# Units of four tiles and single tiles taken in turn, as two streams with buffers of their own

### Which function is being tuned?

```python
vals = jnp.where(valid[..., None], x[:, None, :, :], big)
sv = jnp.sort(vals, axis=2)                  # neighbours sorted, per channel
m = valid.sum(-1)                            # number of neighbours, differs by node
for tau, wt in zip([0.25, 0.5, 0.75], [0.25, 0.5, 0.25]):
    pos = jnp.clip(tau * (mf - 1.0), 0.0)
    ...
    q = gather(lo) * (1.0 - frac) + gather(hi) * frac
    agg = agg + wt * q
```

### What does the change do?

The two pipelines become two streams, `q` (units of four) and `s` (single tiles), each with keys, neighbour lists, half buffers, weights, results and semaphores of its own; the sort's two work buffers stay shared. Every engine runs one loop of rounds: in round u it takes unit u of stream q, if there is one, and then unit u of stream s. The loop has one body for all levels: which level's code a unit needs is found by a chain of comparisons of u with the levels' ends (on DVE once for the search and once for the sort, on POOL once). A level may now have no units, a unit of four is made only of four counted tiles (the last such level keeps at least one), and level 48 moves behind 64 in the order of single tiles. POOL loads the next keys ahead of a unit's gathers and no longer behind its store.

```diff
-FLOW = ((48, 1), (128, 1), (256, 4), (64, 1), (40, 1), (32, 1), (24, 1), (20, 1), (16, 1), (12, 1), (10, 1), (8, 1))
+FLOW = ((128, 1), (256, 4), (64, 1), (48, 1), (40, 1), (32, 1), (24, 1), (20, 1), (16, 1), (12, 1), (10, 1), (8, 1))
...
+                done(v.tensor_copy(part[:], order_i[:]),
+                     v.tensor_scalar(quads_i[:], total_i[:, QUADS], TOGETHER.bit_length() - 1, None,
+                                     ALU.logical_shift_right),
...
+                done(v.tensor_scalar(four[:, QUADS], quads_i[:], float(TOGETHER), None, ALU.mult),
...
-                done(v.tensor_scalar(quads_i[:], quads_i[:], TOGETHER.bit_length() - 1, None, ALU.logical_shift_right))
-                done(v.tensor_scalar(four[:, QUADS], quads_i[:], float(TOGETHER), float(TOGETHER), ALU.mult, ALU.max))
-                done(v.tensor_tensor(total[:, QUADS], total[:, QUADS], four[:, QUADS], ALU.subtract),
+                done(v.tensor_tensor(four[:], four[:], least_four[:], ALU.max))
+                done(v.tensor_tensor(total[:, flow], total[:, flow], four[:, flow], ALU.subtract),
                      v.tensor_tensor_scan(quads_end[:], ones[:, 0:NL], four[:], 0.0, ALU.mult, ALU.add),
...
+                done(v.tensor_tensor(total[:, flow], total[:, flow], least[:, flow], ALU.max))
...
+        @dataclass
+        class Stream:
+            name: str
+            together: int
+            levels: tuple
+            most_cap: int
+            end_at: int
+            def place(self):
...
+                self.nbr = [csb(f"nbr_{self.name}{h}", [P, together * self.half], I32) for h in "ab"]
+                self.gathering = [csb(f"gathering_{self.name}{h}", [P, min(together * self.half * C, FLOW_FLOATS // 2)],
+                                      F32) for h in "ab"]
...
+                 self.weights_wanted, self.weights_ready, self.go_a, self.go_b, self.begun_a, self.begun_b,
+                 self.gathered_a, self.gathered_b, self.agg_ready, self.agg_begun, self.agg_stored) = (
...
+        quads = Stream("q", TOGETHER, tuple(range(QUADS.start, QUADS.stop)), Q_CAP, AT_QUADS).place()
+        singles = Stream("s", 1, tuple(range(len(FLOW))), MAX_FLOW, 0).place()
+        STREAMS = (quads, singles)
...
-        PIPELINES = ((TOGETHER, QUAD_LEVELS), (1, list(range(len(FLOW)))))
...
+        def by_level(eng, levels, ends, u, body):
+            if len(levels) == 1:
+                body(levels[0])
+                return
+            with eng.If(u < ends[0]):
+                body(levels[0])
+                eng.nop()
+            with eng.Else():
+                by_level(eng, levels[1:], ends[1:], u, body)
+                eng.nop()
+            eng.nop()
+        def each_round(eng, ends, unit):
+            rounds = eng.value_load(tiles_of[0:1, AT_ROUNDS:AT_END], min_val=1, max_val=MOST_TILES)
+            def both(u):
+                for stream in STREAMS:
+                    with eng.If(u < ends[stream.name][-1]):
+                        unit(stream, u)
+                        eng.nop()
+                    with eng.Else():
+                        eng.nop()
+                    eng.nop()
+            for_tiles(eng, MOST_TILES, rounds, both, False)
...
+                ends = {st.name: load_ends(act, st)[-1:] for st in STREAMS}
+                for st in STREAMS:
+                    take_ids(st, 0)
+                for st in STREAMS:
+                    keys_are_in(st)
...
+                each_round(act, ends, unit)
...
+                def unit(st, u):
+                    get(pool, st.go_a)
+                    load_keys(st)
+                    begin(st.gathered_a, st.begun_a)
+                    def gather(level):
                         cap, groups = FLOW[level]
                         width, half = C // groups, first_half(cap)
                         rows_of = x1_rows.rearrange("n (g c) -> (n g) c", g=groups)
-                        def unit(_, cap=cap, width=width, half=half, rows_of=rows_of):
-                            get(pool, go_a)
-                            begin(gathered_a, begun_a)
-                            gather_rows(gather_half[0], nbr_half[0], half, together, width, rows_of, gathered_a)
-                            get(pool, go_b)
-                            begin(gathered_b, begun_b)
-                            gather_rows(gather_half[1], nbr_half[1], cap - half, together, width, rows_of, gathered_b)
-                            store_agg(together)
-                            load_keys(together)
-                        for_tiles(pool, most_units(together, level), count_units(pool, together, level), unit, False)
-                    store_agg(together)
+                        gather_rows(st, 0, half, width, rows_of, st.gathered_a)
+                        get(pool, st.go_b)
+                        begin(st.gathered_b, st.begun_b)
+                        gather_rows(st, 1, cap - half, width, rows_of, st.gathered_b)
+                    by_level(pool, st.levels, ends[st.name], u, gather)
+                    store_agg(st)
+                for st in STREAMS:
+                    load_keys(st)
+                each_round(pool, ends, unit)
...
-                def find_neighbours(level, together):
+                def find_neighbours(st, level):
...
-                def unit(level, together, following):
+                        done(*[v.tensor_scalar(st.nbr_next[:, at:at + high - low], found[:, low:high], float(-groups),
...
+                def hand_over(st, part):
+                    n = st.together * st.half
+                    return v.tensor_copy(st.nbr[part][:], st.nbr_next[:, part * n:(part + 1) * n])
...
-                    if following is not None:
-                        find_neighbours(following, together)
-                    else:
-                        get(dve, keys_ready)
-                        dve.sem_inc(keys_free, 1)
...
-                                                                (begun_b, gathered_b, go_b))):
...
-                        to_pool = [hand_over(following, together, part)] if following is not None else []
-                        done(*to_pool, *emit_stage(v, gather_half[part], slots[0], width, k, *mine, [], src_from=low))
-                        if following is not None:
-                            dve.sem_inc(go, 1)
+                        done(hand_over(st, part),
+                             *emit_stage(v, st.gathering[part], slots[0], width, k, *mine, [], src_from=low))
+                        dve.sem_inc(go, 1)
...
+                def find(st, u):
+                    get(dve, st.keys_ready)
+                    with dve.If(u < ends[st.name][-1]):
+                        by_level(dve, st.levels, ends[st.name], u, lambda level: find_neighbours(st, level))
+                        dve.nop()
+                    with dve.Else():
+                        dve.nop()
+                    dve.sem_inc(st.keys_free, 1)
+                def unit(st, u):
+                    find(st, u + 1)
+                    by_level(dve, st.levels, ends[st.name], u, lambda level: sort_and_sum(st, level))
+                    dve.sem_inc(st.weights_wanted, 1)
+                    dve.sem_inc(st.agg_ready, 1)
...
+                    dve.sem_inc(st.weights_wanted, 1)
+                    find(st, 0)
+                    done(hand_over(st, 0), hand_over(st, 1))
+                    dve.sem_inc(st.go_a, 1)
+                    dve.sem_inc(st.go_b, 1)
                     restart()
-                    for i, level in enumerate(levels):
-                        n = count_units(dve, together, level)
-                        if most_units(together, level) > 1:
-                            for_tiles(dve, most_units(together, level) - 1, n - 1,
-                                      lambda _: unit(level, together, level), False)
-                        unit(level, together, levels[i + 1] if i + 1 < len(levels) else None)
-                    get(dve, weights_wanted)
-                    get(dve, agg_begun)
-                    dve.wait_ge(agg_stored, 16 * together)
-                restart()
+                each_round(dve, ends, unit)
+                for st in STREAMS:
+                    get(dve, st.weights_wanted)
+                    get(dve, st.agg_begun)
+                    dve.wait_ge(st.agg_stored, 16 * st.together)
```

More of the change, by code:

```diff
@@ L1 @@
 from contextlib import ExitStack
+from dataclasses import dataclass
 import concourse.bass as bass
@@ L742, in bsem @@
                 return bctx.enter_context(nc.semaphore(name))
-            NL = len(LEVELS)
             AT_ONCE = 4
@@ L839, in done @@
                     dve.wait_ge(step, count[0])
-                done(v.memset(meta[:], 0.0), v.memset(four[:], 0.0),
+                done(v.memset(least[:], 0.0), v.memset(least_four[:], 0.0))
+                done(v.memset(meta[:], 0.0), v.memset(four[:], 0.0), v.memset(least[:, 0:1], 1.0),
```

(153 more changed lines are left out.)

143 lines of the change are left out of this document (68 added, 75 removed).

### What did one profiled run look like?

The page is one execution under the profiler, slowest core; times in us unless marked ns, Lnnn a source line. Parts: engine busy times, 40 slices in busy tenths (PEclk is TensorE's granted clock), DMA queues, the critical chain, the costliest instruction groups (busy, mean ns, idle before and its releaser), DMA issues. The chain is left out here.

```text
span 3563.9 us, 16569 instructions
## 1 busy us (share of the span) xinstructions
PE 670.1 (19%) x2604; PEld 313.1 (9%) x2604; DVE 2526.0 (71%) x3711; ACT 546.7 (15%) x1096; POOL 1937.0 (54%) x1623
## 2 busy tenths in 40 slices
PE   5777777743000000000000000000000000000008
PEld 2333333311000000000000000000000000000005
DVE  5777777777367557785636888980079998888865
ACT  3444555522000000001100000000000000000111
POOL 0000000000688777777775878987786665765651
PEclk8888888877555555555555555555555555555555
DMA  2222222010111111111121110000000010111113
GB/s 103 80 79 79 79 79 79 33 30 13 33 29 32 34 24 32 44 34 35 45 45 24 24 26 8 2 5 6 7 16 13 15 19 17 28 25 27 29 33 69
DMA packets 122901, 128.13 MB, mean 36 GB/s; under 512 B 76566, under 2 KB 80976, under 8 KB 122834
## 3 DMA queue, kind: packets, MB, share of 16 engines
q0 software_dynamic: 54704, 64.07, 8.9%
q1 hardware_dynamic: 68130, 63.46, 5.5%
HBM read 104.01 MB, written 23.73 MB: 36 GB/s over the span
## 5 line engine op out<-in xcount | busy, mean ns | idle before, releaser
L1172 POOL DMA_INDIRECT gathering_a<-x_rows,nbr_a x732 | 991.0, 1354 | 256.3 <-issue 250.2
L964 DVE TENSOR_TENSOR slots<-slots 128x512 f32<-128x512 f32 (+19 forms) x949 | 948.5, 1047 | 17.4
L1172 POOL DMA_INDIRECT gathering_b<-x_rows,nbr_b x706 | 728.5, 1032 | 218.2 <-issue 207.5
L512 PE MATMUL wide_ps<-slots,z 128*64 128x512 f32 x768 | 378.1, 644 | 110.9 <-DVEq L608 95.4
L498 POOL TENSOR_TENSOR rstd<-var,power 128x8 f32<-128x8 f32 x8 | 13.1, 1637 | 691.2 <-DVEq L711 691.2
L1070 PE MATMUL join_ps<-narrow_agg,ident 128*32 128x16 f32 x8 | 0.6, 216 | 1896.3 <-DVEq L1284 1896.3
L1235 DVE COPY nbr_b<-nbr_next 128x16 int32<-128x16 int32 (+11 forms) x33 | 6.3, 192 | 476.1 <-DMA gathering_b<-x_rows,nbr_b 472.6
L941 DVE MAX8 found<-keys 128x8 f32<-128x1024 f16 x198 | 243.1, 1228 | 119.2 <-remote 88.5
L1108 ACT COPY flow_record<-record_next 128x8 f32<-128x8 f32 (+1 forms) x33 | 6.8, 205 | 1862.5 <-DVEq L1290 1849.2
L1153 POOL DMA_INDIRECT keys<-key_rows,flow_ids x79 | 96.1, 1216 | 249.4 <-issue 159.5
L968 DVE COPY slots<-slots 128x512 f32<-128x512 f32 (+14 forms) x516 | 197.0, 422 | 0.0
(11 more groups left out here) (203 smaller groups left out, 1758.2 us busy)
## 6 DMA issues: line engine op xcount, KB each, us to landing
slots<-in_adj SPq DMA_DIRECT2D x8, 4096.0 KB, 12.9
key_rows<-key_out SPq DMA_DIRECT2D x8, 2048.0 KB, 7.0
gathering_a<-x_rows,nbr_a POOLq DMA_INDIRECT x732, 2.5
gathering_b<-x_rows,nbr_b POOLq DMA_INDIRECT x706, 2.5
x_sb<-in_x SPq DMA_DIRECT2D x8, 256.0 KB, 3.2
xT_sb<-in_xT SPq DMA_DIRECT2D x8, 256.0 KB, 3.8
x_rows<-x_sb SPq DMA_DIRECT2D x8, 256.0 KB, 2.6
slots<-x_rows SPq DMA_DIRECT2D x8, 256.0 KB, 5.1
```

Of the source, the lines that this page charges most:

```text
L512: mm = nc.tensor.matmul(wide_ps[0:C, bass.ts(g, 512)], z[:, j, :], adjT_sb[:, j, bass.ts(g, 512)], start=(j == 0), stop=(j == T - 1))
L964: ops.append(v.tensor_tensor(view(dst, window, to), view(src, window, -src_from), view(src, window, k - src_from), op))
L1172: pool.indirect_dma_start(buf[:, (k * together + j) * width:(k * together + j + 1) * width], None, rows_of, bass.IndirectOffsetOnAxis(ap=n ...
```

### How long did it take before?

| what | value |
|---|---|
| time, median of 3 | 3559.36 us (3559.22 to 3564.78) |
| the profiled execution's own time | 3565.88 us |
| its span in the trace | 3563.9 us |
| DVE busy | 2526.0 us, 71% |
| POOL busy | 1937.0 us, 54% |
| ACT busy, PE busy | 546.7 us, 670.1 us |
| indirect DMAs issued by POOL: gathers into half a, half b | 732 (mean 1354 ns), 706 (mean 1032 ns) |
| indirect DMAs issued by POOL: keys, result stores | 79 (mean 1216 ns), 74 (mean 1087 ns) |
| DVE copies within the sort | 516, 197.0 us |

### Faster or slower?

The kernel now needs 1.7% more time.

The changed kernel takes 3620.28 us (median of 4 runs, 3615.49 to 3626.76) against 3560.14 us of the kernel before on the same chip: a ratio of 1.0167, with a 95% interval of 1.0146 to 1.0189. It is slower by 60 us. The profiled execution has a span of 3613.5 us, 49.6 us more than the span of before.

What follows compares the result with a forecast made beforehand. POOL's issuing of indirect DMAs was taken to bound the quantile stage: 2296 - 6 (fewer key loads) + 100 (jumps) + 20 (end) = 2410 us, 46 us less than now, so 3513 us for the kernel, range 3430 to 3600 us.

Steps and rivals of the forecast that it cites:

- POOL's issuing bounds the stage, and interleaving can win its idle time: Quantile stage: POOL's indirect-DMA issuing needs about 2296 of 2456 us; most of the 160 us idle should go.
- 100 us for comparisons and jumps on POOL: POOL's way to each unit's level code: 3 us for each of about 33 units, little of it hidden.
- The end, rounds with single tiles alone, leaves POOL idle another 20 us: End of the quantile stage: some five rounds with single tiles alone add 20 us of POOL idle time.
- DVE, with 1825 us of work and perhaps 250 us of jumps, stays below POOL: DVE over the quantile stage: its work plus perhaps 250 us of jumps stays below POOL's time, though close.
- The rival: DVE's level chains: jumps over 250 us make DVE and POOL wait in turn, near 3620 us; slower by over 0.2%: 0.28.

### Why was the prediction wrong?

The prediction was 3513 us, 46 us faster; measured were 3620 us, 60 us slower. The main cause is shown: DVE reaches the code of a unit's level by a chain of comparisons that jumps over the code of all earlier levels, and behind 2700 us, where POOL's issuing no longer fills the time, DVE's way to the sort lies on the path, 9 to 16 us for each small tile. With a tree in place of the chain on DVE, and all else as in the changed kernel, it took 3552 us (0.9960 of before, interval 0.9947 to 0.9973, where the changed kernel had 1.0167): 68 us by the medians, more than the whole loss. Half of that was gained in the four last rounds, in which single tiles are alone, and half in the paired rounds ahead of them.

- **POOL's issuing bounds the stage, and interleaving can win its idle time.** Right, and it did as long as both streams had much to gather: from 1000 to 2700 us POOL is filled but for 11 us, where before it was idle 40. The idle time of the stage was put at 160 us and was some 190: a gap was counted for each of the kernel's 1591 issues, and about 1500 lie in the stage.
- **100 us for comparisons and jumps on POOL, of which running instructions hide little.** Wrong in place. POOL's time up to 2700 us is full of issues and their gaps without any such term, and with the chain left on POOL and a tree on DVE alone the kernel took 3552.31 us, against 3552.22 us with the tree on both. POOL's chain was worth nothing.
- **The end, rounds with single tiles alone, leaves POOL idle another 20 us.** This is the step that failed. From 2700 us to the last store POOL was idle 207 us, 167 of them behind 3200 us. It waits there for DVE: a single tile of cap 10 took 43 us, of which 30 are DVE's way to a search and to a sort, where the kernel before took 18.8 us for one of cap 12. With the tree on DVE POOL is still idle 130 us behind 2700 us, so the 20 us would have been too few without the chain as well. Taken together, 120 us were put beside POOL's issuing for jumps and idle time and 218 were measured, and the 16 us by which the way from the last store to the next stage's first load grew (12.3 to 28.6 us) were not in the sum.
- **DVE, with 1825 us of work and perhaps 250 us of jumps, stays below POOL.** The jumps were put too low (the idle time ahead of searches and sorts, some of it other waits, rose from 95 to 435 us), but the sum is not what failed: a sum over the stage says nothing of its end. There POOL has little to issue and waits for DVE's leave, and each of DVE's jumps is on the path.
- **The rival, false branches over a level's code of a microsecond or more that make DVE and POOL wait for each other in turn, with 3620 us.** Its price holds on DVE: 16.16 us past the sort code of ten levels is some 1.6 us for each, and one more pass with as many comparisons and nothing between them cost some 20 us in the whole kernel. The waiting goes one way only: in the last rounds POOL waits for DVE, and DVE finds its gathers landed. That its time is the measured one is in part luck, since no sum led to it.

The Trainium skill, "Runtime: NRT & Kernel Launch", section "Instruction fetch mechanics", says that a taken branch whose target lies outside the two pages at hand forces a DMA fetch of the target page before execution goes on. The traces agree as far as they show it: the instruction queue went from 60 to 431 packets, and a chain over long bodies took 16 us where one over empty bodies left no mark ahead of the last tiles. They don't bear out a fixed price for each packet: with the tree on DVE alone there were 417 and the time fell by 68 us.

The Trainium skill, "Advanced Engine Details and Errata", section "Control Flow Timing", gives about 108 ns for a compare-and-branch. An estimate by that page is 1.2 us for eleven; no run here measured one by itself, and the added pass over empty bodies left less than that ahead of the last tiles, and 1.5 to 3.3 us ahead of a search in the last eight rounds in which both streams have work.

The interleaving is worth something: with the tree the last store comes 28 to 29 us earlier than before (3432.6 against 3461.0 us), of which the way from there to the next stage's first load gives back 16. The rest of the forecast gain is missing in the last rounds: with the tree POOL is idle 108 us behind 3200 us, and the wait ahead of the search of the last single tiles is still 13 to 17 us. These rounds also pass over the code of the stream that is empty. That this makes up the rest wasn't tested.

### What carries over to other kernels?

When loops of their own are folded into one loop that picks its code at run time, count the jumps over long code on each engine and price them from level changes in the trace of before; then place them. Here those under a filled POOL were free, and those on DVE behind it, where POOL has too little to issue, stood on the path. If code must be picked by comparisons, let the units that nothing overlaps find theirs first, or use a tree. A stretch in which no engine is busy points to waits or control flow; the packets of the instruction queue, here 431 against 60, are a hint that code is being fetched.

### What did the runs show of the hardware that was not expected?

- A chain past seven levels' sort code took DVE 11.34 us, past eight 13.53, past ten 16.16 and past eleven 16.19 us; eleven comparisons over empty bodies left no mark ahead of the last tiles within the 1 us by which such waits differ, and 1.5 to 3.3 us in the last eight rounds in which both streams have work.
- These waits go in steps of 2 to 3 us (8.5, 11.3, 13.5, 16.2), and edits elsewhere in the program moved single ones by 2 to 3 us, up or down. A fetch that is needed or not, depending on where code lies, would look so; it wasn't measured by itself.
- POOL's chain, 10 us ahead of a unit's gathers at the end, is not seen in rounds where POOL is filled: ahead of the gathers of the units of four its longest gap into half a is 0.4 us.
- A change of the loop's nesting alone (287 rounds at most lowered to 32) lengthened the wait at the head of each paired round from about 9.7 to about 12.1 us and the kernel by 22 to 27 us, and why stays open. Differences of this size between versions of a program with much control flow needn't come from what was edited. The 68 to 73 us of the tree are above it, two forms of the tree and a chain that asks for the last level first gave them within 0.3 us of each other, and the wait that fell is the one that the edits aimed at.
